# Routing straight from the un-normalised residual rows, two pairs sooner, in an attention and mixture-of-experts kernel

## The chip, the cores and the metric

The kernel runs on one core of a Trainium2 chip. The metric is the device time of one execution in microseconds, lower is better. Times before and after are medians of several executions on the same chip, and the trace is one further execution under the hardware profiler. Engines are named as the profile names them: PE (matrix), DVE (vector), ACT (scalar), POOL (GpSimd), SP (the queue that issues most transfers).

## The reference, cut to what matters

```python
x = x + xattn(layernorm(x), ctx, ctx, ...)      # mLSTM heads: decay matrix, scores, RMS-normed heads
t = layernorm(x)                                # 2048 tokens x 256
logits = t @ switch_w + switch_b                # 8 experts
route  = argmax(softmax(logits)); p = max(softmax(logits))
y = gelu(t @ w1[e] + b1[e]) @ w2[e] + b2[e]     # e = route of the token
x = x + y * p
```

`x` is 16 sequences of 128 tokens by 256; a layer norm takes the mean off a row and divides by the square root of variance + 1e-5. Below, x1 is the x after the attention, that is the rows which both the second layer norm and the last sum read.

## The kernel before

The work has four stages.

- From 0 to about 38 us: layer norm of x, transposes, gates, and the exponents of the decay matrices.
- From 38 to 133 us: attention, over 8 pairs of sequences (`PAIRS`), `attention(i)` on each engine. Beside it the expert weights come in (2 MB per expert) and are split into a high and a low half: ACT sums squares (`squares`, line 700) and writes the high part (`hi`, line 732), DVE writes the low part (`lo`, line 1252).
- To about 166 us: the last pairs' logits, then one long DVE chain that sorts tokens into 23 tiles of 128 by expert.
- The rest: the feed-forward over the 23 tiles. POOL gathers 128 rows into `row_ring` (line 628), DVE splits them in two f16 halves (`tokens`, lines 1404 and 1409), PE transposes and multiplies, ACT takes the gelu, POOL adds the results into `out` by an indirect transfer (line 641).

Each engine executes its own instructions strictly in the order written, and waits on semaphores in that order. For pair j the way from attention to logits is:

1. DVE divides the heads (`divide`, lines 1191 to 1199), ACT squares them (745), DVE sums the squares (`sum_squares`, 1207), ACT makes the scale (`rms`, 751 and 754).
2. POOL, in `residual(j)`, multiplies (567) and adds to the row (574): this signals `x1_ready`. POOL runs `residual(i - 1)` in its round i, after the query copies (586) of pair i + 1.
3. DVE takes mean and variance of x1 (`stats_x1`, 1220 and 1225), ACT turns the variance into 1/deviation (`rstd`, 672 and 674), DVE normalises (`norm_x1`, 1236): this signals `normed_ready`.
4. SP stores the normalised rows (494), PE transposes them (`turn_x1`, 945), ACT copies them out of PSUM (`x1_cols`, 739), PE multiplies by the router's weights (`route`, 933), DVE adds the bias (`take_logits`, 1241).

In `attention(i)` the DVE does `stats_x1(i - 2)` and `norm_x1(i - 3)`, PE does `turn_x1(i - 4)` and `route(i - 5)`. What is left over of this at the end, after pair 7, is written out one by one: routes of pairs 3 to 7, norms of 5 to 7.

PE's order in `attention(i)` is: `scores(i, 0)` (897, 899, 907), `route`, `sums(i)` (888), `turn_x1`, `values(i - 1, 1)` (924), `scores(i, 1)`, `values(i, 0)`. ACT's is: `decays(2i, 0)` (724), `x1_cols`, `squares(i + 1, 0)`, `hi(i, 0)`, `decays(2i + 1, 1)`, `square_heads(i - 1)`, `hi(i, 1)`, `squares(i + 1, 1)`, `rms(i - 1)`, `rstd`. DVE's is: `products(2i)` (1171), `scale(i)` (1260 to 1266), `norm_x1`, `divide(i - 1)`, `stats_x1`, `lo(i, 0)`, `products(2i + 1)`, `sum_squares(i - 1)`, `lo(i, 1)`. `idle(n, bank)` (820) are filler matmuls whose results nobody reads.

## Time and profile before

| | us |
|---|---|
| median of 3 runs | 321.32 (320.46 to 322.94) |
| profiled execution, its own time | 318.67 |
| its span, first to last instruction | 316.9 |
| mean granted clock of PE | 0.985 |

The profiled execution is 2.65 us below the median. The page gives each engine's busy time, the span in 40 slices, the chain of work that ended last, and the costliest groups. In a timeline row the columns are start, length, engine, line, operation, output<-input, shape and count, and in brackets how long the engine had been idle and what released it. Rows of several merged instructions carry a count at the end (x8). Lines of the form "A:B" give the busy time of each engine in that stretch, then PE's granted clock (1.00 is 2.4 GHz, 0.50 is 1.2 GHz), the DMA share and GB/s.

### The profile page before, as it was taken

Reading aid. Unit: us, or ns where it says so; the run is one execution under the profiler, and the core shown is the slowest. Engines: PE = TensorE matmul, PEld = TensorE weight load, DVE = VectorE, ACT = ScalarE, POOL = GpSimd, SP = SyncE. Lnnn points to the kernel's source line nnn. Section 1 sums busy time; section 2 is a strip of 40 time slices with the busy share of each in tenths; the row PEclk is TensorE's granted clock in tenths of the full one; section 3 lists DMA queues with packets and bytes.
Section 4 is the critical chain, followed back from the end, with each engine's and each line's share of the span. In section 5 each row is a group of like instructions: output and inputs, shape, how many; then the busy total and the mean of one; then the engine's idle time right before and its main releaser. Section 6 shows DMA issues by size and latency. Waiting matters only on the chain.

```text
span 316.9 us, 8221 instructions
## 1 busy us (share of the span) xinstructions
PE 286.8 (90%) x2414; PEld 200.4 (63%) x2414; DVE 244.6 (77%) x614; ACT 181.5 (57%) x353; POOL 139.0 (44%) x155
## 2 busy tenths in 40 slices
PE   7999888998979898878977999999999999999990
PEld 3997344644646565556434777777777777777750
DVE  4673575999999999976893677887887888878761
ACT  5565695999998996731200745544554554455430
POOL 7400043587356667053047215445445355242343
PEclk9999999999999999997999999999999999999996
DMA  6899499468641570103602412422213123212100
GB/s 146 297 365 340 126 331 300 144 207 290 216 137 43 186 226 28 43 33 131 200 2 81 170 35 35 66 36 38 55 27 46 41 35 45 32 20 27 19 10 0
DMA packets 30708, 36.52 MB, mean 115 GB/s; under 512 B 6016, under 2 KB 26688, under 8 KB 30544
## 3 DMA queue, kind: packets, MB, share of 16 engines
q1 hardware_dynamic: 23824, 29.80, 28.3%
q0 software_dynamic: 4416, 5.12, 9.9%
q10 hardware_dynamic: 2432, 1.11, 1.2%
q8 instruction: 23, 0.38, 0.5%
q14 instruction: 13, 0.11, 0.1%
HBM read 28.48 MB, written 8.45 MB: 117 GB/s over the span
## 4 chain that ended last, share of the span: by engine, by line
PE 57%; DVE 19%; issue 11%; DMA 5%; ACT 4%; SPq 1%; POOLq 1%; DVEq 0%; POOL 0%; ACTq 0%
PE psum L1016 21%; PE psum L1035 19%; PE psum L849 4%; DVE shared L1171 4%; DMA shared<-decay_dram 2%; PE psum L907 2%; PE psum L820 2%; PE psum L1003 2%; DVE shared L1376 2%; DVE shared L1236 1%; PE psum L933 1%; PE psum L836 1%; PE psum L924 1%; ACT weights L732 1%; ACT shared L700 1%
## 5 line engine op out<-in xcount | busy, mean ns | idle before, releaser
L804 ACT ACTIVATE shared<-psum,b_cols,gelu_scale 128x128 f32<-128x128 f32 x184 | 69.1, 456 | 82.9 <-PE psum L1016 82.9
L1016 PE MATMUL psum<-shared,weights 128*128 128x128 f16 x1104 | 93.3, 220 | 1.4 <-DVE shared L1416 1.2
L1016 PEld LDWEIGHTS psum<-shared,weights 128*128 x1104 | 77.6, 98 | 26.0 <-issue 3.1
L1035 PE MATMUL psum<-weights,shared 128*128 x368 | 87.6, 327 | 0.9
L641 POOL DMA_INDIRECT out_dram<-shared,scatter_now x23 | 41.3, 1795 | 65.8 <-DVE shared L1446 65.8
L586 POOL COPY shared<-weights 32x256 f32<-32x256 f32 x48 | 24.5, 511 | 41.9 <-PE psum L907 38.5
L1252 DVE SCALAR_TENSOR_TENSOR weights<-weights,weight_scale 128x2048 f16<-128x2048 f32 (+1 forms) x16 | 37.9, 2367 | 2.8 <-ACT weights L732 2.4
L924 PEld LDWEIGHTS psum<-shared 128*128 128x128 f32 x256 | 30.0, 192 | 9.5 <-issue 7.9
L1426 DVE SCALAR_TENSOR_TENSOR shared<-shared,hidden_scale 128x512 f16<-128x512 f32 x46 | 34.6, 751 | 1.6
L924 PE MATMUL psum<-shared 128*128 128x96 f32 x256 | 31.5, 276 | 3.6 <-DVE shared L1199 2.4
L732 ACT ACTIVATE weights<-weights,weight_scale 128x2048 f16<-128x2048 f32 (+1 forms) x16 | 32.0, 1998 | 4.6 <-DVE weight_scale L1266 4.6
L1423 DVE TENSOR_SCALAR shared<-shared,hidden_scale 128x512 f16<-128x512 f32 x46 | 22.4, 486 | 12.3 <-ACT shared L804 12.3
L700 ACT ACTIVATE shared<-weights 128x2048 f16<-128x2048 f32 (+1 forms) x16 | 30.5, 1905 | 1.5 <-DMA weights<-in_L_ffn_w_dram 1.5
L1035 PEld LDWEIGHTS psum<-weights,shared 128*128 128x128 f16 x368 | 26.7, 98 | 7.0 <-issue 1.7
L820 PE MATMUL psum<-mask,identb 128*128 128x512 bf16 x126 | 30.0, 387 | 0.0
L567 POOL TENSOR_TENSOR shared<-shared,head_rms 128x512 f32<-128x512 f32 x8 | 16.9, 2113 | 27.1 <-ACT head_rms L754 27.1
L628 POOL DMA_INDIRECT shared<-normed_dram,gather_now x19 | 20.0, 1050 | 13.9 <-DVE shared L1409 9.3
L907 PE MATMUL psum<-shared,weights 128*128 128x512 f32 x48 | 23.7, 617 | 2.2 <-DVE shared L1171 1.5
L1171 DVE SCALAR_TENSOR_TENSOR shared<-psum,shared 128x512 f32<-128x512 f32 x32 | 20.5, 679 | 4.7 <-PE psum L907 2.7
L820 PEld LDWEIGHTS psum<-mask,identb 128*128 128x128 bf16 x126 | 12.5, 101 | 12.5 <-issue 0.6
L1438 DVE SCALAR_TENSOR_TENSOR shared<-psum,y_scale,shared 128x256 f32<-128x256 f32 x23 | 11.1, 484 | 10.5 <-PE psum L1035 9.1
L724 ACT ACTIVATE shared<-psum 128x512 f32<-128x512 f32 x32 | 17.4, 587 | 2.5 <-PE psum L899 2.1
(185 smaller groups left out, 374.2 us busy)
## 6 DMA issues: line engine op xcount, KB each, us to landing
weights<-in_L_ffn_w_dram SPq DMA_DIRECT2D x16, 1024.0 KB, 7.5
rows<-in_x_dram SPq DMA_DIRECT2D x8, 256.0 KB, 6.5
shared<-in_ctx_dram SPq DMA_DIRECT2D x8, 256.0 KB, 5.8
shared<-in_ctx_dram SPq DMA_DIRECT2D x16, 128.0 KB, 2.3
normed_dram<-shared SPq DMA_DIRECT2D x8, 256.0 KB, 2.2
out_dram<-rows SPq DMA_DIRECT2D x1, 2048.0 KB, 7.9
late_dram<-weights ACTq DMA_DIRECT2D x4, 256.0 KB, 5.8
shared<-late_dram SPq DMA_DIRECT2D x4, 256.0 KB, 7.3
```

Of the source, the lines that this page charges most:

```text
L641: pool.indirect_dma_start(out=out_f, out_offset=bass.IndirectOffsetOnAxis(ap=scatter_now[:, u:u + 1], axis=0), in_=y_tile[:, u % 2, :], in ...
L700: nc.scalar.activation(junk, raw(e)[:, HALF * j:HALF * (j + 1)], ACT.Square, accum_out=partial_sums[:, j:j + 1]).then_inc(sq_done, 1)
L732: nc.scalar.activation(part(e, W1HI + HALF * h, HALF), raw(e)[:, HALF * h:HALF * (h + 1)], ACT.Copy, scale=scale_of(e, h)).then_inc(hi_rea ...
L804: ins = nc.scalar.activation(hidden[:, q, P * c:P * (c + 1)], hidden_ps[q][c // 4][:, P * (c % 4):P * (c % 4 + 1)], ACT.Gelu_apprx_tanh, b ...
L820: nc.tensor.matmul(psum[:, bank, :], stationary, moving, start=True, stop=True)
L907: nc.tensor.matmul(score_ps[k], columns_at(b)[:, D + P * k:D + P * (k + 1)], q_diag[:, b % 2, G * P * k:G * P * (k + 1)], start=True, stop ...
L924: last = nc.tensor.matmul(target, decay[:, q, P * h:P * (h + 1)], moving, start=True, stop=True)
L1016: last = nc.tensor.matmul(hidden_ps[q][c // 4][:, P * (c % 4):P * (c % 4 + 1)], part(e, w_at + F * k + P * c, P), tok_cols[:, q, P * (KC * ...
L1035: last = nc.tensor.matmul(out_, hid16[:, q, FC * P * j + P * c:FC * P * j + P * (c + 1)], w, start=(c == 0 and j == 0), stop=(c == FC - 1 ...
L1171: nc.vector.scalar_tensor_tensor(half, score_ps[k], HD ** -0.5, half, ALU.mult, ALU.mult).then_inc(product_ready, 1)
L1252: nc.vector.scalar_tensor_tensor(part(e, W1LO + HALF * h, HALF), raw(e)[:, HALF * h:HALF * (h + 1)], scale_of(e, h), part(e, W1HI + HALF * ...
L1426: nc.vector.scalar_tensor_tensor(hid16[:, q, FC * P + a:FC * P + b], hidden[:, q, a:b], hidden_scale[:, ds(e, 1)], hid16[:, q, a:b], ALU.m ...
```

## The change

The router no longer reads normalised rows. With m the mean and r the reciprocal deviation of a row, ((x1 - m) r) W = r (x1 (W - column mean of W)), since the centred weights give zero on a constant row. So:

- PE sums the columns of the router's weights (two matmuls against ones), DVE subtracts 1/256 of them from the weights (`centred_ready`). PE waits for it before the attention.
- `turn_x1(j)` transposes x1 itself and waits on `x1_ready` in place of `normed_ready`. It moves from `attention(j + 4)` to `attention(j + 2)`; `x1_cols` moves with it, `route(j)` and `take_logits(j)` from `attention(j + 5)` to `attention(j + 3)`.
- `norm_x1` is gone. `take_logits` is two instructions that multiply by r and add the bias.
- Each row of `rows` is 258 words: mean and variance are written behind the row, ACT turns the variance into r in place, and SP stores 258 words per token to `x1_dram`.
- The gathers fetch 258 words, and `tokens` has one instruction more, which normalises the tile's rows into `token_rows`, and one more wait.
- DVE and ACT run all 8 pairs written out; before, pairs 5 and 6 were a loop.
- The end after pair 7 has fewer steps left and other fillers.

The orders of POOL and of everything else in ACT's and PE's `attention` stay.

```diff
-        rows = sb("rows", [P, B, D])
+        rows = sb("rows", [P, B, RW])          # RW = D + 2
@@ SP
-                sp.wait_ge(normed_ready, j + 1)
-                sp.sem_inc(waited[2], 1)
-                sp.dma_start(normed_dram...[at(2 * j, 2)]..., normed_of(j)).then_inc(normed_stored, 16)
+                sp.wait_ge(rstd_ready, PAIRS + j + 1)
+                sp.dma_start(x1_dram...[at(2 * j, 2)]..., rows[:, at(2 * j, 2), :]).then_inc(x1_rows_stored, 16)
@@ ACT
-                last = moments[:, :, 1]
+                last = moments[:, :, 1] if has(i, 0, PAIRS) else rows[:, 2 * (i - PAIRS):2 * (i - PAIRS) + 2, D + 1]
@@ ACT attention
-                if has(i, 4, PAIRS):
-                    x1_cols(i - 4)
+                if has(i, 2, PAIRS):
+                    x1_cols(i - 2)
@@ ACT after the last pair
-            x1_cols(PAIRS - 4)
+            rstd(2 * PAIRS - 2)
+            x1_cols(PAIRS - 2)
             square_heads(PAIRS - 1)
             rms(PAIRS - 1)
-            x1_cols(PAIRS - 3)
-            rstd(2 * PAIRS - 2)
-            x1_cols(PAIRS - 2)
+            x1_cols(PAIRS - 1)
             rstd(2 * PAIRS - 1)
-            x1_cols(PAIRS - 1)
@@ PE ahead of the attention
+            for k in range(KC):
+                last = nc.tensor.matmul(csum_ps, ones32[:], router_w[:, k, 0:E], start=(k == 0), stop=(k == KC - 1))
+            last.then_inc(csum_done, 1)
...
             pe.wait_ge(b1_sums_ready, 1)
+            pe.wait_ge(centred_ready, 1)
@@ PE
             def turn_x1(j):
-                pe.wait_ge(normed_ready, j + 1)
+                pe.wait_ge(x1_ready, j + 1)
...
-                                                   normed_of(j)[:, q, P * k:P * (k + 1)], ident[:])
+                                                   row(2 * j + q, P * k, P), ident[:])
@@ PE attention
-                if has(i, 5, PAIRS):
-                    route(i - 5)
+                if has(i, 3, PAIRS):
+                    route(i - 3)
                 if has(i, 1, PAIRS):
                     sums(i).then_inc(logits_done, 1)
-                if has(i, 4, PAIRS):
-                    turn_x1(i - 4)
+                if has(i, 2, PAIRS):
+                    turn_x1(i - 2)
                 if has(i, 1, PAIRS):
                     values(i - 1, 1)
@@ PE after the last pair
-            for j, n in zip(range(PAIRS - 5, PAIRS), (0, 4, 7, 4, 4)):
+            for j, n, m in ((PAIRS - 3, 0, 0), (PAIRS - 2, 2, 5), (PAIRS - 1, 2, 0)):
                 idle(n, 0)
-                pe.wait_ge(logits_read, j + 5)
+                pe.wait_ge(logits_read, j + 3)
                 route(j).then_inc(logits_done, 1)
                 if j + 1 < PAIRS:
+                    idle(m, 0)
                     turn_x1(j + 1)
@@ DVE
+            dve.wait_ge(csum_done, 1)
+            for k in range(KC):
+                centred = nc.vector.scalar_tensor_tensor(router_w[:, k, 0:E], csum_ps, -1.0 / D, router_w[:, k, 0:E],
+                                                         ALU.mult, ALU.add)
+            centred.then_inc(centred_ready, 1)
...
-                    ins = nc.vector.bn_aggr(moments[:, q, :], stat6[:, q, :])
+                    ins = nc.vector.bn_aggr(row(2 * j + q, D, 2), stat6[:, q, :])
...
-            def norm_x1(j):
...
             def take_logits(j):
-                return nc.vector.tensor_tensor(...)
+                dve.wait_ge(rstd_ready, PAIRS + j + 1)
+                for q in range(2):
+                    b = 2 * j + q
+                    ins = nc.vector.scalar_tensor_tensor(logits[:, b, :], logit_ps[:, GW * q:GW * q + E],
+                                                         row(b, D + 1, 1), router_bias[:], ALU.mult, ALU.add)
+                return ins
@@ DVE attention and after the last pair
-                if has(i, 3, PAIRS):
-                    norm_x1(i - 3)
...
-            peeled(dve, attention, 0, 5, PAIRS - 1, PAIRS)
+            for i in range(PAIRS):
+                attention(i)
             divide, sum_squares = after_heads(PAIRS - 1)
-            late_logits(PAIRS - 5)
-            norm_x1(PAIRS - 3)
+            late_logits(PAIRS - 3)
+            stats_x1(PAIRS - 2)
             divide()
             sum_squares()
-            late_logits(PAIRS - 4)
-            stats_x1(PAIRS - 2)
-            norm_x1(PAIRS - 2)
-            late_logits(PAIRS - 3)
-            stats_x1(PAIRS - 1)
-            norm_x1(PAIRS - 1)
             late_logits(PAIRS - 2)
             scales()
+            stats_x1(PAIRS - 1)
             late_logits(PAIRS - 1)
@@ DVE tokens
-                nc.vector.tensor_scalar(tok16[:, q, 0:D], row_ring[:, u, :], TOKEN_SCALE, None,
+                if not (isinstance(s, int) and s < 1):
+                    dve.wait_ge(tok_ready, s)
+                nc.vector.tensor_scalar(token_rows, row_ring[:, u, 0:D], row_ring[:, u, D:D + 1],
+                                        row_ring[:, u, D + 1:D + 2], ALU.subtract, ALU.mult).then_inc(tok_normed, 1)
+                dve.wait_ge(tok_normed, s + 1)
+                nc.vector.tensor_scalar(tok16[:, q, 0:D], token_rows, TOKEN_SCALE, None,
                                         ALU.mult).then_inc(tok_step, 1)
```

## Rows read from the trace of the kernel before

**Rows 1.** The page: busy time of each engine.
```profile
PE 286.8 (90%) x2414; PEld 200.4 (63%) x2414; DVE 244.6 (77%) x614; ACT 181.5 (57%) x353; POOL 139.0 (44%) x155
```

**Rows 2.** Busy time by stretch: five pairs, first and sum.
```profile
62.20:73.60 11.40, 10.68 (x58) 6.61 (x58) 11.08 (x23) 11.06 (x16) 8.62 (x11) 1.00 0.76 269
...
sum 61.40, PE 54.47 PEld 33.68 DVE 59.22 ACT 57.30 POOL 40.52; mean PE 10.89 PEld 6.74 DVE 11.84 ACT 11.46 POOL 8.10
```

**Rows 3.** Timeline of POOL, residuals of pairs 0, 1, 5 and 7.
```profile
63.37 1.26 POOL L574 TENSOR_TENSOR rows<-rows,shared 128x512 f32<-128x512 f32 x1 [0.18 <-POOL shared L567]
...
72.56 2.05 POOL L567 TENSOR_TENSOR shared<-shared,head_rms 128x512 f32<-128x512 f32 x1 [1.74 <-ACT head_rms L754]
74.79 1.26 POOL L574 TENSOR_TENSOR rows<-rows,shared 128x512 f32<-128x512 f32 x1 [0.18 <-POOL shared L567]
...
121.96 2.60 POOL L567 TENSOR_TENSOR shared<-shared,head_rms 128x512 f32<-128x512 f32 x1 [0.45 <-ACT head_rms L754]
124.73 1.26 POOL L574 TENSOR_TENSOR rows<-rows,shared 128x512 f32<-128x512 f32 x1 [0.18 <-POOL shared L567]
...
142.66 1.30 POOL L574 TENSOR_TENSOR rows<-rows,shared 128x512 f32<-128x512 f32 x1 [0.18 <-POOL shared L567]
```

**Rows 4.** Timeline of PE in pair 7: transposes and values.
```profile
123.01 0.63 PE L945 MATMUL psum<-ident,shared 128*128 128x128 f32 x4
123.48 1.92 PE L924 MATMUL psum<-shared 128*128 128x96 f32 x16
```

**Rows 5.** Timeline of DVE, pairs 2, 3 and the last low-half split.
```profile
64.58 0.23 DVE L1191 SCALAR_TENSOR_TENSOR head_norm<-psum,exp_negmax 128x8 f32<-128x8 f32 x2
...
66.28 0.74 DVE L1220 BATCH_NORM_STATS2 stat<-rows 128x6 f32<-128x256 f32 x2
...
67.33 2.32 DVE L1252 SCALAR_TENSOR_TENSOR weights<-weights,weight_scale 128x2048 f16<-128x2048 f32 x1
69.56 1.28 DVE L1171 SCALAR_TENSOR_TENSOR shared<-psum,shared 128x512 f32<-128x512 f32 x2
70.76 0.67 DVE L1207 TENSOR_REDUCE head_rms<-shared 128x16 f32<-128x512 f32 x1
71.36 2.34 DVE L1252 SCALAR_TENSOR_TENSOR weights<-weights,weight_scale 128x2048 f16<-128x2048 f32 x1
...
75.99 0.80 DVE L1236 TENSOR_SCALAR shared<-rows,moments 128x256 f32<-128x256 f32 x2
...
133.37 2.34 DVE L1252 SCALAR_TENSOR_TENSOR weights<-weights,weight_scale 128x2048 f16<-128x2048 f32 x1
```

**Rows 6.** Timeline of ACT in pair 5, and the last squared heads.
```profile
111.22 0.60 ACT L739 ACTIVATE shared<-psum 128x512 f32<-128x512 f32 x1 [0.23 <-PE psum L945]
...
115.53 1.06 ACT L724 ACTIVATE shared<-psum 128x512 f32<-128x512 f32 x2
...
139.36 0.63 ACT L745 ACTIVATE shared<-shared 128x512 f32<-128x512 f32 x1 [2.46 <-DVE shared L1199]
```

**Rows 7.** Busy time by stretch, one microsecond each, with PE's granted clock.
```profile
47.00:48.00 1.00, 0.00 (x0) 0.00 (x0) 1.00 (x1) 0.15 (x2) 1.00 (x1) 1.00 0.20 56
140.00:141.00 1.00, 0.09 (x1) 0.00 (x0) 0.98 (x3) 0.26 (x1) 0.00 (x0) 1.00 0.00 0
...
143.00:144.00 1.00, 0.03 (x1) 0.00 (x0) 1.00 (x1) 0.00 (x0) 1.00 (x2) 0.79 0.00 0
```

**Rows 8.** Timeline of PE after the last pair: transposes of pairs 6 and 7.
```profile
144.18 1.12 PE L945 MATMUL psum<-ident,shared 128*128 128x128 f32 x4 [1.15 <-DVE shared L1236]
...
147.76 0.60 PE L945 MATMUL psum<-ident,shared 128*128 128x128 f32 x4
```

**Rows 9.** Timeline of PE ahead of the attention: a sum against ones.
```profile
35.61 0.39 PE L881 MATMUL psum<-b_partial,ones 128*128 128x8 f32 x2 [0.47 <-DVE b_partial L1159]
```

**Rows 10.** Timeline of DVE: first step of the sorting chain.
```profile
150.48 0.28 DVE L1326 TENSOR_REDUCE shared<-logits 128x16 f32<-128x128 f32 x1
```

**Rows 11.** Who waited for whom in the feed-forward, 172 to 300 us.
```profile
DVE shared L1438 <- PE psum L1035: 9.1, 20, 0.8
```

More of the change, by code:

```diff
@@ L380, in in_fours @@
                 body(s, s % 4)
-        def normed_of(j):
-            return squared.rearrange("p (q d) -> p q d", q=2) if isinstance(j, int) and j == PAIRS - 2 else normed
         class TileExperts:
@@ L517, in _ @@
             sp.wait_ge(x1_ready, PAIRS)
-            sp.dma_start(out.rearrange("b s d -> s b d"), rows[:, :, :]).then_inc(x1_stored, 16)
+            sp.dma_start(out.rearrange("b s d -> s b d"), rows[:, :, 0:D]).then_inc(x1_stored, 16)
             sp.wait_ge(row_in[3], 16)
@@ L572, in residual @@
                 pool.sem_inc(waited[1], 1)
-                two = rows[:, at(2 * j, 2), :]
+                two = rows[:, at(2 * j, 2), 0:D]
                 nc.gpsimd.tensor_tensor(two, two, heads, ALU.add).then_inc(x1_ready, 1)
@@ L1213, in stats_x1 @@
             def stats_x1(j):
-                if not (isinstance(j, int) and j == 0):
+                if j >= 1:
                     dve.wait_ge(moments_done, PAIRS + j)
-                    dve.wait_ge(normed_ready, j)
                 dve.wait_ge(x1_ready, j + 1)
-                dve.sem_inc(waited[0], 1)
                 for q in range(2):
@@ L1222, in stats_x1, with take_logits @@
                 dve.wait_ge(stats_done, PAIRS + j + 1)
[L1223 removed]
                 for q in range(2):
[L1225 removed]
+                    ins = nc.vector.bn_aggr(row(2 * j + q, D, 2), stat6[:, q, :])
                 ins.then_inc(moments_done, 1)
[L1228 removed]
+            def take_logits(j):
                 dve.wait_ge(rstd_ready, PAIRS + j + 1)
[L1230 to L1234 removed]
                 for q in range(2):
[L1236 to L1244 removed]
+                    b = 2 * j + q
+                    ins = nc.vector.scalar_tensor_tensor(logits[:, b, :], logit_ps[:, GW * q:GW * q + E],
+                                                         row(b, D + 1, 1), router_bias[:], ALU.mult, ALU.add)
+                return ins
             def late_logits(j):
[L1247 removed]
+                dve.wait_ge(logits_done, j + 4)
                 take_logits(j).then_inc(logits_read, 1)
@@ L1257, in scale @@
                 dve.wait_ge(logits_done, i + 1)
-                if has(i, 5, PAIRS):
-                    take_logits(i - 5)
+                if has(i, 3, PAIRS):
+                    take_logits(i - 3)
                 nc.vector.tensor_copy(square_sums[:, at(i, 1), :].rearrange("p a j -> p (a j)"),
@@ L1303, in _ @@
             lo(0, 0)
[L1304 removed]
+            for i in range(PAIRS):
+                attention(i)
             divide, sum_squares = after_heads(PAIRS - 1)
[L1308 to L1309 removed]
+            late_logits(PAIRS - 3)
+            stats_x1(PAIRS - 2)
             divide()
             sum_squares()
[L1312 to L1317 removed]
             late_logits(PAIRS - 2)
             scales()
+            stats_x1(PAIRS - 1)
             late_logits(PAIRS - 1)
[L1323 removed]
+            dve.wait_ge(logits_read, PAIRS + 3)
             by_tile = lambda v: v.rearrange("p (b e) -> p b e", e=E)
```

50 lines of the change are left out of this document (19 added, 31 removed).

## The prediction

> **What bounds the kernel now.** I read the page first: PE and DVE are the busiest engines over the span [rows 1], but the change lies almost wholly in the attention, so I read that stage by stretches. There a pair takes 12.3 us (61.40 / 5), of which DVE is busy 11.84, ACT 11.46, PE 10.89 and POOL 8.10 [rows 2]. DVE sets the pace and ACT is close behind, so a new wait of more than about half a microsecond in the loop has nowhere to hide. Then I read the timelines of POOL, PE, DVE and ACT for the places which the change couples [rows 3 to 6], then the end after pair 7 [rows 7, 8, 10], the start [rows 9] and the waits of the feed-forward [rows 11].
>
> **The wait that the loop gets.** What matters is when `x1_ready` comes. Residual(5) ends at 124.73 + 1.26 = 125.99 [rows 3]. In the same pair, 7, PE is at its transposes at 123.01 [rows 4]. Before, these were for pair 3 and waited for nothing. Now they are for pair 5, and PE would stand there for 3.0 us. The same holds in every pair from 2 to 7, six times. Behind the waiting transposes on PE are `values(i - 1, 1)`, whose end frees DVE's `divide`, and `scores(i, 1)`; on ACT, `x1_cols` waits for the transposes, with `squares`, `hi(i, 0)` and `decays(2i + 1)` behind it.
>
> The wait doesn't fade away, because what it holds up leads to the next residual. From x1_ready of one pair to that of the next, DVE's branch is:
>
> - transposes 0.47 (123.01 to 123.48), values 1.92 [rows 4], hand-over 0.1;
> - divide 1.70 (64.58 to 66.28), statistics 1.05 (to 67.33), lo(i, 0) 2.23 (to 69.56), products 1.20 (to 70.76), sum_squares 0.60 (to 71.36) [rows 5];
> - from the start of lo(i, 1) at 71.36 [rows 5] to the end of the residual, 74.79 + 1.26 = 76.05 [rows 3]: 4.69. POOL's multiply starts at 72.56 but ends only 0.9 us after DVE's lo, which runs to 73.70; so I keep it tied to lo;
> - hand-over 0.05.
>
> Sum: 14.0 us. With the longer multiply of pair 5 (2.60 for 2.05, rows 3) and lo's stretched by POOL's copies it is 14.3; I take 14.15. ACT's branch is shorter: transposes and hand-over 0.6, then from x1_cols at 111.22 to the decays at 115.53 it takes 4.3 [rows 6], so hi(i, 0) is done 4.9 us after x1_ready, when DVE gets to lo(i, 0) after 0.47 + 1.92 + 0.1 + 1.70 + 1.05 = 5.2.
>
> Before, the five steps from x1_ready of pair 0 (63.37 + 1.26 = 64.63) to that of pair 5 (125.99) took 61.4 us [rows 3]. Now they take 5 x 14.15 = 70.8: **+9.4** (8.7 to 10.1). The saved norm_x1, 0.72 to 0.80 per pair [rows 5], and the dearer take_logits fall into DVE's new idle time of some 2.5 us before divide: 0.
>
> In pair 7, from x1_ready(5) to the start of lo(7, 1), the new chain needs 0.47 + 1.92 + 0.1 + 1.70 + 1.05 + 2.23 + 1.20 + 0.60 = 9.3; before it was 133.37 [rows 5] - 125.99 = 7.4: **+1.9**.
>
> **PE's clock.** PE works 10.9 us per pair [rows 2], so in a pair of 14.15 it idles some 3 us, nearly all in one piece ahead of the transposes. In the trace an almost empty microsecond at 47 leaves the granted clock at 1.00, but within the one from 143 to 144 (mean 0.79) it falls from 2.4 to 1.2 GHz, after an idle stretch from 140 on and in another of 1.15 [rows 7, 8]. The transposes that follow take 1.12 instead of 0.60 [rows 8]. The new gap lies between these two cases. One fall costs at least 0.5 (the transposes alone) and at most about 2.5 (transposes and values at half the clock, 0.47 + 1.92 again). I take a fall in three pairs of six at 1.5: **+4.5**, bounds 0 and 15.
>
> A rule for this is in the Trainium skill, "TensorE: Matmul & The Clock Gate", section "HAM oscillation — how this bites in real kernels": where every pass of a loop has a long wait in the matmul stream, the clock is given back and taken away in every pass. By that rule the fall would come six times, which is a rival below with its own time; the trace has shown the fall after two gaps close together, not yet in a loop.
>
> **The end after pair 7.** Measured from t, the start of lo(7, 1): before, the logits are complete and the sorting chain starts at 150.48 [rows 10], t + 17.1. Now: x1_ready(6) at t + 4.7 to 4.9; statistics 1.05, now ahead of divide; divide 1.70; from the squaring of the heads to the end of residual(7), 142.66 + 1.30 - 139.36 = 4.60 [rows 3, 6]; transposes 0.60 [rows 8]; ACT's copy 0.60 [rows 6]; the route 1.1, estimated as 8 matmuls at the pace of the values (16 in 1.92 [rows 4]) with its drain; taking the logits and hand-overs 0.3. That is t + 14.9, **-2.2** at full clock. PE waits again ahead of the last transposes for almost 3 us, and at half clock transposes and route cost 0.5 and 0.9 more: -0.8. I take **-1.5**. rstd(7) runs on ACT beside the route; the store of `out` is issued some 2 us before the sort and has the 16 us of the sort to land.
>
> **Start and feed-forward.** The column sums are two matmuls like the one at 35.61 (0.39 with its load [rows 9]), then two small DVE operations and a wait of PE: 0.6 us ahead of the first scores. The next exponents' transfer is then issued later, but it queues behind 2 MB of weights, so part is covered: **+0.3** (0 to 0.6). In the feed-forward `tokens` gains one instruction like norm_x1's, 0.80 / 2 = 0.40 [rows 5]. Once, ahead of the first tile, it is on the path: **+0.4**. In the 23 tiles DVE has waited 20 times for PE at line 1438, 9.1 us together [rows 11], 0.45 each time, and as long again for ACT; this covers 0.40. If that cover is gone it costs 23 x 0.40 = 9.2. The two more words per gathered row (1032 bytes for 1024) go with transfers that are four tiles ahead; I put them at nothing.
>
> **Sum.** 9.4 + 1.9 + 4.5 - 1.5 + 0.3 + 0.4 = +15.0. The profiled execution took 318.67 (span 316.9), which gives 333.7; the median is 2.65 higher, 321.32, and the forecast for it is **336.3**.
>
> **The rivals.**
>
> - The clock holds. For: full clock over an empty microsecond at 47 [rows 7], and one gap, not two. Then 9.4 + 1.9 - 2.2 + 0.7 = +9.8: 331.1.
> - The clock falls in every pair, at about 2 us each: 9.4 + 1.9 + 12 - 0.8 + 0.7 = +23.2: 344.5.
> - The wait is partly absorbed. DVE is idle more, so POOL's copies and its multiply meet less of its work; if the residual came 1.2 us sooner after lo's start, the step would be 12.95. Then 64.8 - 61.4 + 1.9 - 1.5 + 0.7 = +4.5: 325.8. Against: the multiply overlaps just that lo, which nothing moves.
> - Faster: the loop keeps its pace and the shorter end pays. DVE gains 0.72 - 0.16 = 0.56 in each of five pairs, 2.8 in all, and 2.2 at the end, against 0.7 spent: 321.3 - 4.3 = 317.0. Its place is the transposes in pairs 2 to 7, its price PE's wait there. It decides once the wait is under about 1 us, DVE's 0.44 of idle [rows 2] with the 0.56 gained; the trace puts it at 3.0 [rows 3, 4].
> - DVE becomes the bound of the feed-forward, +9.2 on top of the forecast: 345.5. Against: its idle time per tile.
>
> **How the numbers follow.** Forecast (two to four falls) 0.48; clock holds 0.22; falls everywhere 0.13; partly absorbed 0.06; faster 0.06; feed-forward 0.05. The predicted time is that of the first, 336.3. The range starts below the case of a holding clock, with the pitch at its lower bound, and reaches into the case of falls in every pair: 329.5 to 345. It leaves out the two cheap cases and the last. What a measurement here can tell from no change is about 1%, 3.2 us: faster by more 0.06, within 0.02 (an absorbed wait at its best), slower 0.92.
>
> **What would show it.** In the profile after: PE idle for about 3 us, released by POOL's add, ahead of the transposes in pairs 2 to 7; residuals ending 14.0 to 14.3 us apart (more where the clock fell); DVE idle some 2.5 us ahead of its divide; about 15 us from the start of the last lo to the sort; the feed-forward's length as before within 1 us. I am wrong if the residuals stay 12.3 apart, and the size is wrong if the granted clock stays at 1.00 over the attention or is at 0.50 in each pair.

## The result and the profile after

| | before | after |
|---|---|---|
| median, us | 321.14 (320.46 to 322.94) | 336.56 (334.63 to 337.75) |
| profiled execution, its own time | 318.67 | 336.01 |
| its span | 316.9 | 334.2 |
| mean granted clock of PE | 0.985 | 0.948 |

The ratio is 1.046 (1.0401 to 1.0518): the change makes the kernel slower by 15.4 us. The profiled executions differ by 17.3, because that of before was shorter than every other execution of its kernel. Here and below, medians are over all executions of a kernel, while ratios, given with a 95% interval, leave out those more than 1.5% above its fastest, so that they are not quite the quotients of the medians.

First the page of after: engine totals (busy us, share of the span, instructions) and two groups of its fifth part (busy us, mean ns, then the idle time ahead and its releaser).

```profile
PE 295.1 (88%) x2408; PEld 207.0 (62%) x2408; DVE 247.4 (74%) x631; ACT 180.9 (54%) x353; POOL 135.5 (41%) x155
...
L567 POOL TENSOR_TENSOR shared<-shared,head_rms 128x512 f32<-128x512 f32 x8 | 12.9, 1610 | 23.5 <-ACT head_rms L754 23.4
L948 PE MATMUL psum<-ident,rows 128*128 128x128 f32 x32 | 5.7, 305 | 17.7 <-POOL rows L574 17.7
```

PE is busy 8.3 us longer than in [rows 1] with six matmuls fewer, so part of it ran at half the clock. And a group of 5.7 us of work, the transposes of x1, has 17.7 us of waiting ahead of it, all for POOL's add. That is the wait that the change put there.

The next view is POOL's timeline, its adds alone (start, length). They end the residuals of pairs 0 to 5. Rows 3 has the same instruction before.

```profile
65.44 1.18 POOL L574 TENSOR_TENSOR rows<-rows,shared 128x512 f32<-128x512 f32 x1 [0.18 <-POOL shared L567]
...
80.84 1.18 POOL L574 TENSOR_TENSOR rows<-rows,shared 128x512 f32<-128x512 f32 x1 [0.18 <-POOL shared L567]
...
94.66 1.18 POOL L574 TENSOR_TENSOR rows<-rows,shared 128x512 f32<-128x512 f32 x1 [0.18 <-POOL shared L567]
...
108.49 1.18 POOL L574 TENSOR_TENSOR rows<-rows,shared 128x512 f32<-128x512 f32 x1 [0.18 <-POOL shared L567]
...
122.31 1.18 POOL L574 TENSOR_TENSOR rows<-rows,shared 128x512 f32<-128x512 f32 x1 [0.18 <-POOL shared L567]
...
138.80 1.18 POOL L574 TENSOR_TENSOR rows<-rows,shared 128x512 f32<-128x512 f32 x1 [0.18 <-POOL shared L567]
```

The steps are 15.40, 13.82, 13.83, 13.82 and 16.49 us, 73.36 in all, for 61.36 before (64.63 to 125.99, [rows 3]). Three of them are the same to a hundredth, and the two long ones have something on top. Equal steps alone say little: before, two steps were 12.30 both, with DVE busy nearly throughout. What points to a closed cycle is equal steps with no engine full, as the next view shows.

The busy times of the three equal steps (PE, PEld, DVE, ACT, POOL, then clock, DMA share, GB/s) stand against [rows 2]:

```profile
82.02:95.84 13.82, 11.36 (x62) 7.42 (x62) 10.90 (x25) 11.42 (x16) 7.46 (x10) 1.00 0.59 199
95.84:109.67 13.83, 11.36 (x62) 7.42 (x62) 10.92 (x25) 11.43 (x16) 7.47 (x11) 1.00 0.24 75
109.67:123.49 13.82, 11.36 (x62) 7.43 (x62) 10.91 (x25) 11.42 (x16) 7.46 (x10) 1.00 0.49 158
```

No engine is full any more: ACT, the busiest, has 2.4 us to spare in 13.82, PE and DVE more. Before, DVE was busy 11.84 of 12.3.

One of those steps on PE, DVE, ACT and POOL, with the links of the cycle:

```profile
109.72 0.66 PE L948 MATMUL psum<-ident,rows 128*128 128x128 f32 x4 [2.47 <-POOL rows L574]
110.22 1.92 PE L927 MATMUL psum<-shared 128*128 128x96 f32 x16
```

```profile
112.18 0.24 DVE L1200 SCALAR_TENSOR_TENSOR head_norm<-psum,exp_negmax 128x8 f32<-128x8 f32 x2 [2.48 <-PE psum L927]
...
113.89 0.74 DVE L1227 BATCH_NORM_STATS2 stat<-rows 128x6 f32<-128x256 f32 x2
114.67 0.25 DVE L1231 BATCH_NORM_AGGREGATE rows<-stat 128x2 f32<-128x6 f32 x2
114.83 2.35 DVE L1249 SCALAR_TENSOR_TENSOR weights<-weights,weight_scale 128x2048 f16<-128x2048 f32 x1
117.10 1.28 DVE L1180 SCALAR_TENSOR_TENSOR shared<-psum,shared 128x512 f32<-128x512 f32 x2
118.29 0.68 DVE L1216 TENSOR_REDUCE head_rms<-shared 128x16 f32<-128x512 f32 x1
118.89 2.34 DVE L1249 SCALAR_TENSOR_TENSOR weights<-weights,weight_scale 128x2048 f16<-128x2048 f32 x1
```

```profile
112.80 1.99 ACT L732 ACTIVATE weights<-weights,weight_scale 128x2048 f16<-128x2048 f32 x1
```

```profile
120.65 1.48 POOL L567 TENSOR_TENSOR shared<-shared,head_rms 128x512 f32<-128x512 f32 x1 [1.86 <-ACT head_rms L754]
122.31 1.18 POOL L574 TENSOR_TENSOR rows<-rows,shared 128x512 f32<-128x512 f32 x1 [0.18 <-POOL shared L567]
```

PE waits 2.47 us for the add, transposes, computes the values; DVE, idle for 2.48, divides, takes statistics, splits the low half, reduces, splits again; POOL multiplies and adds until 123.49, and PE is released again. Nowhere between is there room.

Where the 17.3 us lie, between fixed points of the two traces (x1_ready(j) is the end of POOL's add for pair j, lo(7, 1) the start of the last low-half split, gather_u the last DVE step ahead of the gathers):

| stretch | before | after | difference | predicted |
|---|---|---|---|---|
| to x1_ready(0) | 64.63 | 66.62 | +2.0 | +0.3 |
| x1_ready(0) to x1_ready(5) | 61.36 | 73.36 | +12.0 | +9.4, and +4.5 for the clock |
| x1_ready(5) to lo(7, 1) | 7.38 | 9.33 | +1.95 | +1.9 |
| lo(7, 1) to the sort | 17.1 | 16.3 | -0.8 | -1.5 |
| sort, to the end of gather_u | 15.3 | 15.3 | 0 | 0 |
| gather_u to first up-projection | 6.54 | 7.26 | +0.7 | +0.4 |
| feed-forward | 144.6 | 146.0 | +1.4 | 0 |

### The profile page after: what moved, and what is told of

Read it like the earlier page. It is cut to its first block, busy times and chain, and to the rows that moved or that the text cites. A ratio compares the mean times of both kernels' runs of the same rounds, so it can differ in the third digit from the quotient of the medians.

```text
span 334.2 us, 8109 instructions
## 1 busy us (share of the span) xinstructions
PE 295.1 (88%) x2408; PEld 207.0 (62%) x2408; DVE 247.4 (74%) x631; ACT 180.9 (54%) x353; POOL 135.5 (41%) x155
## 4 chain that ended last, share of the span: by engine, by line
PE 56%; DVE 12%; ACT 8%; POOL 6%; DMA 6%; issue 6%; POOLq 1%; DVEq 0%; SPq 0%; ACTq 0%
PE psum L1020 19%; PE psum L1039 18%; PE psum L927 4%; PE psum L848 4%; POOL shared L567 3%; PE psum L910 3%; ACT shared L700 3%; ACT weights L732 2%; POOL rows L574 2%; DMA shared<-decay_dram 2%; DMA shared<-late_dram 2%; PE psum L948 2%; PE psum L1007 1%; DVE shared L1367 1%; PE psum L902 1%
## 5 line engine op out<-in xcount | busy, mean ns | idle before, releaser
L586 POOL COPY shared<-weights 32x256 f32<-32x256 f32 x48 | 26.9, 560 | 56.9 <-PE psum L910 53.9
L1249 DVE SCALAR_TENSOR_TENSOR weights<-weights,weight_scale 128x2048 f16<-128x2048 f32 x16 | 37.6, 2347 | 2.4 <-ACT weights L732 2.4
L927 PEld LDWEIGHTS psum<-shared 128*128 128x128 f32 x256 | 32.6, 203 | 5.1 <-issue 4.4
L927 PE MATMUL psum<-shared 128*128 128x96 f32 x256 | 33.1, 286 | 0.3 <-DVE shared L1180 0.3
L732 ACT ACTIVATE weights<-weights,weight_scale 128x2048 f16<-128x2048 f32 x16 | 31.9, 1996 | 2.4 <-DVE weight_scale L1263 2.4
L700 ACT ACTIVATE shared<-weights 128x2048 f16<-128x2048 f32 x16 | 30.5, 1905 | 3.1 <-PE psum L891 3.1
L628 POOL DMA_INDIRECT shared<-x_dram,gather_now x19 | 20.3, 1071 | 17.3 <-DVE shared L1405 10.0
L910 PE MATMUL psum<-shared,weights 128*128 128x512 f32 x48 | 25.5, 656 | 0.0
L567 POOL TENSOR_TENSOR shared<-shared,head_rms 128x512 f32<-128x512 f32 x8 | 12.9, 1610 | 23.5 <-ACT head_rms L754 23.4
L948 PE MATMUL psum<-ident,rows 128*128 128x128 f32 x32 | 5.7, 305 | 17.7 <-POOL rows L574 17.7
L819 PEld LDWEIGHTS psum<-mask,identb 128*128 128x128 bf16 x116 | 12.4, 109 | 13.4 <-issue 3.8
```

Source lines behind the costliest of these rows:

```text
L586: nc.gpsimd.tensor_copy(q_diag[own, b % 2, :].rearrange("p (k c) -> p k c", k=KC)[:, :, P * g:P * (g + 1)], columns_at(b)[own, 0:D].rearra ...
L700: nc.scalar.activation(junk, raw(e)[:, HALF * j:HALF * (j + 1)], ACT.Square, accum_out=partial_sums[:, j:j + 1]).then_inc(sq_done, 1)
L732: nc.scalar.activation(part(e, W1HI + HALF * h, HALF), raw(e)[:, HALF * h:HALF * (h + 1)], ACT.Copy, scale=scale_of(e, h)).then_inc(hi_rea ...
L819: nc.tensor.matmul(psum[:, bank, :], stationary, moving, start=True, stop=True)
L910: nc.tensor.matmul(score_ps[k], columns_at(b)[:, D + P * k:D + P * (k + 1)], q_diag[:, b % 2, G * P * k:G * P * (k + 1)], start=True, stop ...
L927: last = nc.tensor.matmul(target, decay[:, q, P * h:P * (h + 1)], moving, start=True, stop=True)
```

## The experiments

The kernels ran in three groups, beside the kernel before on the same chip, whose medians were 322.35, 322.2 and 322.16. "Step" below is the time from one POOL add to the next.

**The wait alone.** One line is added to the kernel before; nothing else of the change is there.

```diff
 PE attention
+                if has(i, 2, PAIRS):
+                    pe.wait_ge(x1_ready, i - 1)
                 if has(i, 4, PAIRS):
                     turn_x1(i - 4)
```

> The kernel before with one wait more and nothing else: in pairs 2 to 7 TensorE waits for x1_ready of the pair two back, at the place where the changed kernel's transposes stand. Theory A (the wait sets a new cycle from residual to residual): the five steps between residuals go from 12.3 to 13.8 us each, +7.8, pair 7 costs +1.9, the end after pair 7 keeps its 17.1 us, and falls of the clock add 0 to 6: 331 to 337. Rival B (the loss comes from the changed kernel's other edits, the rows of 258 words, the column sums, the extra instruction per tile): 321 to 322.

Measured 338.47 (336.88 to 342.06), ratio 1.0456 (1.0388 to 1.0524). A loss as large as that of the change is there without the change. The profiled execution, at 342.06 the longest of its five, had a mean clock of 0.931. Its PE rows, where each has a wait for POOL's add:

```profile
67.19 3.00 PE L924 MATMUL psum<-shared 128*128 128x96 f32 x16 [2.85 <-POOL rows L574]
81.93 2.03 PE L924 MATMUL psum<-shared 128*128 128x96 f32 x16 [1.50 <-POOL rows L574]
95.53 1.12 PE L945 MATMUL psum<-ident,shared 128*128 128x128 f32 x4 [3.53 <-POOL rows L574]
112.27 0.66 PE L945 MATMUL psum<-ident,shared 128*128 128x128 f32 x4 [0.69 <-POOL rows L574]
126.92 1.11 PE L945 MATMUL psum<-ident,shared 128*128 128x128 f32 x4 [2.74 <-POOL rows L574]
145.30 0.66 PE L945 MATMUL psum<-ident,shared 128*128 128x128 f32 x4 [2.66 <-POOL rows L574]
```

The shortest step is 13.60. The transposes with 1.12 and the values with 3.00 ran at half the clock. It came out a little above the 331 to 337 expected, which already had the unchanged end in it; the executions had mean clocks of 0.931 to 0.948, which points to a clock dearer than the 0 to 6 us allowed for it. That the ratio is so close to that of the change is in part chance: this kernel keeps the longer end and lacks what the change costs in the feed-forward.

**Fillers in the gap.** After, with 10 filler matmuls ahead of the wait, so that PE works while it waits. The fillers write the PSUM bank that ACT's copy of x1 reads, hence the second wait, for the copy of the pair before.

```diff
                 if has(i, 2, PAIRS):
+                    if i >= 3:
+                        pe.wait_ge(ncols_ready, i - 2)
+                    idle(10, 6)
                     turn_x1(i - 2)
```

> The changed kernel with ten filler matmuls (2.2 us at full clock) ahead of each of the six waiting transposes, so that TensorE is busy while it waits. Theory A: the granted clock stays at 1.00 in the loop, the steps are all 13.8 us, the cycle itself stays: 331 to 334. Rival C (the falling clock is the whole loss and the wait is hidden): steps back at 12.3, 321 to 324. Rival D (the clock matters nothing): 336 to 337.

Measured 331.29 (331.18 to 335.03), ratio 1.0297 (1.021 to 1.0384), mean clock of the profiled execution 0.971. PE's row at the same place:

```profile
105.70 2.32 PE L819 MATMUL psum<-mask,identb 128*128 128x512 bf16 x10
108.31 0.66 PE L948 MATMUL psum<-ident,rows 128*128 128x128 f32 x4 [0.29 <-POOL rows L574]
```

Steps: 13.83, 13.82, 13.83, 13.82, 14.47. So the cycle does not care whether PE is busy or idle while it waits, and what the falling clock costs is about 336.56 - 331.29 = 5.3 us, with executions of either kernel some 3 to 4 us apart. This splits the loss into its two parts. The last step, 14.47 at full clock, has 0.65 that is neither; **a third buffer** comes back to it.

**One pair later.** All steps of x1 on PE and ACT are kept, but one pair later in the loop. After the last pair the order and the fillers follow suit.

```diff
 PE attention
-                if has(i, 3, PAIRS):
-                    route(i - 3)
+                if has(i, 4, PAIRS):
+                    route(i - 4)
...
-                if has(i, 2, PAIRS):
-                    turn_x1(i - 2)
+                if has(i, 3, PAIRS):
+                    turn_x1(i - 3)
 ACT attention
-                if has(i, 2, PAIRS):
-                    x1_cols(i - 2)
+                if has(i, 3, PAIRS):
+                    x1_cols(i - 3)
 DVE: take_logits likewise; after the last pair divide and sum_squares ahead of stats_x1
```

> The changed kernel with transposes, copies, routes and logits one pair later (transposes of i-3, route of i-4), and in the end after pair 7 the heads divided ahead of the statistics. Theory A: x1_ready has come long before TensorE is at the transposes, nothing waits, steps are 12.0 to 12.3 us, the end after pair 7 takes some 13.5 us in place of 17.1, start and feed-forward cost about 2: 317 to 320. Rival B (the other edits cost): 325 or more.

Measured 315.98 (313.89 to 318.17), ratio 0.9763 (0.9692 to 0.9833): the wait is gone and the kernel is faster than before. Steps 11.23, 11.41, 11.23, 11.22, 12.85. All else of the change, the centred weights, the wider rows, the normalisation by tile, is in this kernel, so none of it is what costs the 15 us.

**Same pair, behind the values.** `turn_x1(i - 2)` stays in `attention(i)`, but as its last step on PE; on ACT `x1_cols` goes behind `hi(i, 1)` (not in the cut below).

```diff
 PE attention
-                if has(i, 2, PAIRS):
-                    turn_x1(i - 2)
                 if has(i, 1, PAIRS):
                     values(i - 1, 1)
                 scores(i, 1)
                 values(i, 0)
+                if has(i, 2, PAIRS):
+                    turn_x1(i - 2)
```

> The changed kernel with the same pairs, but the transposes stand behind TensorE's values(i,0) at the end of the pair, and ScalarE's copy behind hi(i,1). Theory A (it is the place in TensorE's order that costs, not the distance in pairs): steps of 12.0 to 12.4 us, end after pair 7 as in the changed kernel (16.3): 319 to 323. Rival E (two pairs are too few wherever the transposes stand): steps stay above 13 us, 330 or more.

Measured 316.42 (315.22 to 319.24), ratio 0.9786 (0.9722 to 0.9849). Better than the 319 to 323 expected. Its steps are 11.23, 11.22, 11.23, 11.63 and 12.84, 58.15 in all for 61.36 before: 3.2 gained in the loop, where the prediction's rival "faster" had 2.8. More came behind it: x1_ready(5) to lo(7, 1) took 6.13 for 7.38, and from there to the sort 16.3 for 17.1. The busy times of a stretch as long as a step, columns as above:

```profile
85.40:96.60 11.20, 11.20 (x63) 7.36 (x62) 10.60 (x25) 11.14 (x17) 7.62 (x11) 1.00 0.74 238
```

Here PE is busy for the whole 11.20, ACT for 11.14 and DVE for 10.60. The bound moved from DVE to PE, with ACT next to it. Against the middle steps before (12.30 and 12.31) that is 1.1 us less, twice the 0.56 that norm_x1 less the dearer logits is worth. Two DVE operations show where DVE gained the rest. In the kernel before (from its execution below), the second of them is normalisation, and the first has 128x2 elements and takes 1.01 us:

```profile
77.01 1.01 DVE L1266 TENSOR_SCALAR weight_scale<-exponent 128x2 int32<-128x2 int32 x1
77.93 0.80 DVE L1236 TENSOR_SCALAR shared<-rows,moments 128x256 f32<-128x256 f32 x2
```

and the same operation in **behind**:

```profile
90.60 0.18 DVE L1263 TENSOR_SCALAR weight_scale<-exponent 128x2 int32<-128x2 int32 x1
```

In the first, POOL's add ran from 76.73 to 77.99, and DVE's small operation ended with it at 78.02. In the second the shorter pass has shifted the two against each other: the add ran from 89.56 to 90.75, and the operation met only its last 0.15 us. That is 0.8 us less on DVE. One pass earlier it started at 79.22 under the end of an add and took 0.33.

**The kernel before once more**, for a look at the start. In the profile after, x1_ready(0) had come 2.0 us late, of which the column sums could explain half a microsecond.

> The kernel before, profiled once more. In the first profile the clock held ahead of the attention, in the changed kernel, with the wait alone and with the fillers it fell there at 50 us (four score matmuls took 3.5 to 3.7 us for 1.98). Theory F (that fall belongs to the start of every one of these kernels and the first profile was one of the executions without it): the score matmuls at 50 us take 3.5 us in at least one of the further executions' clocks, and a span near 320 goes with a mean clock of 0.97. Rival G (the column sums cause the fall): this profile is again like the first, clock 0.985, 317.

Measured 322.34, clock 0.971. One stretch of it and the matmuls in that place, then the same of after:

```profile
50.00:51.00 1.00, 1.00 (x2) 0.50 (x2) 0.00 (x0) 0.60 (x1) 0.00 (x0) 0.50 1.02 422
```

```profile
50.28 3.18 PE L907 MATMUL psum<-shared,weights 128*128 128x512 f32 x4
```

```profile
50.00:51.00 1.00, 1.00 (x2) 0.50 (x2) 0.00 (x0) 0.83 (x2) 0.00 (x0) 0.57 0.99 406
```

```profile
50.17 3.65 PE L910 MATMUL psum<-shared,weights 128*128 128x512 f32 x4
```

The clock falls at about 50 us in the kernel before too, where in the profile that the prediction read it had held, and x1_ready(0) came at 65.09 + 1.27 = 66.36, 1.7 us later than in that profile. So most of the +2.0 in the table need not be the change's. The reverse case is on record too: **behind and a shorter end**, further down, has the column sums and an unchanged start, and in its profile the clock held at 50 us:

```profile
50.07 1.99 PE L910 MATMUL psum<-shared,weights 128*128 128x512 f32 x4
```

```profile
63.67 1.18 POOL L574 TENSOR_TENSOR rows<-rows,shared 128x512 f32<-128x512 f32 x1 [0.18 <-POOL shared L567]
```

There x1_ready(0) came at 64.85, 0.2 after the 64.63 of the first profile. By these two profiles the sums cost 0.2 us at this point when the clock holds.

**No column sums.** After, with the two matmuls, the two DVE operations and the wait for them taken out.

> The changed kernel without the column sums and their subtraction, with TensorE's wait for them gone too; the router's weights are not centred, so the logits lack that part. Theory F: the first scores start 0.5 to 0.6 us sooner and nothing more: 335.5 to 336.5. Rival G (the sums cost the 2 us of the start): 334 to 334.8.

Measured 339.24 (335.48 to 341.01), ratio 1.0451 (1.0393 to 1.0509), mean clocks 0.924 to 0.951. That is above the 335.5 to 336.5 expected, though it does less work. In its profile, with a clock of 0.934, four of five steps are long (15.43, 15.14, 13.82, 15.42, 16.48), where in that of after two are. Nothing as small as the price of the sums can be read out of executions that spread over 5.5 us; the 0.2 above is the better figure.

**Between the values and the scores.** How much of the cycle hangs on the place of the transposes on PE alone? They go behind `values(i - 1, 1)`; `x1_cols` stays where it is on ACT.

```diff
-                if has(i, 2, PAIRS):
-                    turn_x1(i - 2)
                 if has(i, 1, PAIRS):
                     values(i - 1, 1)
+                if has(i, 2, PAIRS):
+                    turn_x1(i - 2)
                 scores(i, 1)
```

> The changed kernel with the transposes one place further back in TensorE's order: behind values(i-1,1), ahead of scores(i,1); ScalarE's copy stays. VectorE's divide no longer waits for the transposes, ScalarE's copy still does. Cycle by ScalarE's branch, from the changed kernel's rows: transposes and hand-over 0.7, then from the copy's start to the residual's start 10.1 and the residual 1.05 + 0.18 + 1.18 with hand-overs 0.1: 13.3 us in place of 13.8, so 5 x 0.5 = 2.5 us off and something for fewer falls of the clock: 331 to 334. Rival H (the heads behind the transposes carry the whole cycle): steps of 11.3 us, 318 to 322.

Measured 330.07 (329.17 to 331.96), ratio 1.0257 (1.0208 to 1.0306). Steps 13.83, 14.38, 13.82, 13.83, 13.83, where I had expected 13.3: a miss. DVE's divide no longer waits, but look one line further, and at ACT:

```profile
111.28 0.25 DVE L1231 BATCH_NORM_AGGREGATE rows<-stat 128x2 f32<-128x6 f32 x2
114.02 2.35 DVE L1249 SCALAR_TENSOR_TENSOR weights<-weights,weight_scale 128x2048 f16<-128x2048 f32 x1 [2.49 <-ACT weights L732]
```

```profile
109.61 0.60 ACT L739 ACTIVATE shared<-psum 128x512 f32<-128x512 f32 x1 [2.33 <-PE psum L948]
110.10 1.90 ACT L700 ACTIVATE shared<-weights 128x2048 f16<-128x2048 f32 x1
...
111.99 1.99 ACT L732 ACTIVATE weights<-weights,weight_scale 128x2048 f16<-128x2048 f32 x1
```

The wait has only moved: ACT stands at `x1_cols`, `hi(i, 0)` is late behind it, and lo(i, 0) on DVE waits 2.49 us for that. The cycle has two branches of the same length, one through PE and DVE and one through ACT, and the one through ACT alone keeps it at 13.83. The expected 13.3 had counted POOL's multiply at 1.05; in these steps it runs beside DVE's lo and takes 1.48. It seems to follow that **behind** needs both its moves, but a kernel that moves only ACT's copy was not run. The profiled execution (330.32) is 5.7 us shorter than that of after: 2.0 in the last pair (the step from pair 5 to 6 is 11.93 for 13.94) and 3.7 in the loop (69.69 for 73.36), where one step was long instead of two.

**Behind, and a shorter end.** As **behind**; after the last pair DVE divides and sums the squares ahead of `stats_x1(6)`, ACT copies x1 ahead of `rstd`, the small operations of `scales()` go behind the start of the sort, and PE has other fillers.

```diff
 DVE after the last pair
             late_logits(PAIRS - 3)
-            stats_x1(PAIRS - 2)
             divide()
             sum_squares()
+            stats_x1(PAIRS - 2)
             late_logits(PAIRS - 2)
-            scales()
             stats_x1(PAIRS - 1)
             late_logits(PAIRS - 1)
 ...
+            scales()
             dve.wait_ge(route_ready, 1)
```

> The transposes behind values(i,0) as in the run of that kind, and the end after pair 7 put in another order: the heads of pair 7 are divided ahead of the statistics of pair 6, ScalarE squares them ahead of the deviation of pair 6, the ten small operations of the feed-forward's scales go behind the sort, where VectorE waits 3.4 us for the first gathered rows, and TensorE has 16 fillers ahead of the last transposes. Theory A: steps stay at 11.2 us, the end after pair 7 takes 12.8 to 13.8 us in place of 16.3: 313 to 315. Rival I (the end isn't bound by this order but by the residual of pair 7 on GpSimd, which nothing moves): 315.5 to 317.

Measured 313.95 (311.96 to 316.52), ratio 0.9757 (0.9712 to 0.9802). From lo(7, 1) at 129.29 to the sort at 142.69 it takes 13.4 us for 16.3 in **behind**, as expected. Part of that is the clock, which was down in the end of **behind** and at full level in this one.

**Raw tokens.** After, with the normalisation of each tile left out, for the terms of the feed-forward.

> The changed kernel without the instruction that normalises a tile's rows and its two waits: the feed-forward works on rows that are not normalised. Theory A (it is on the path once, ahead of the first tile, and hidden in the other tiles): from the release of the gathers to the first up-projection 6.5 us in place of 7.3, the tiles as long as in the changed kernel to within 0.5: 335.5 to 336.3. Rival J (it also delays each tile a little; the changed kernel's feed-forward was 1.4 us longer): 333.5 to 335.

Measured 337.34 (334.02 to 338.88), ratio 1.0459 (1.0392 to 1.0527), at mean clocks of 0.927 to 0.950; after had 0.941 to 0.955. That is above both ranges expected. The time shows nothing, again since the falling clock in the attention spreads it by 5 us. From gather_u to the first up-projection it took 6.57 us for 7.26 in after, as expected: the normalisation costs 0.7 there. The waits of DVE (total, times, longest, in us) do show something. In after, over 188 to 316 us:

```profile
DVE shared L1434 <- PE psum L1039: 7.3, 18, 0.7
DVE shared L1419 <- ACT shared L803: 3.4, 7, 1.6
```

In this kernel, over 190 to 318 us:

```profile
DVE shared L1414 <- ACT shared L803: 10.6, 23, 0.7
DVE shared L1429 <- PE psum L1039: 8.8, 20, 0.8
```

Without the normalisation DVE waits 19.4 us, with it 10.7: 8.7 less, against 21 instructions in that stretch at 0.41, 8.5 us. The added work is paid out of DVE's idle time; of the 23 waits for ACT, 7 are left.

**A third buffer.** The fifth step, from pair 4 to pair 5, is longer in **fillers**, **one pair later** and **behind** (14.47, 12.85, 12.84), at full clock too. POOL's query copies of the last sequences (line 586) wait there for columns that SP loads late. In after:

```profile
135.07 1.97 POOL L586 COPY shared<-shared 32x256 f32<-32x256 f32 x3 [5.98 <-DMA shared<-late_dram]
```

and SP's issue of that load:

```profile
132.26 0.34 SPq L457 DMA_DIRECT2D shared<-late_dram  x1
```

The load waits for scores, which wait for PE. In **fillers** POOL waited there 3.77 us for the late columns, and in the kernel before it was idle for 2.70 us until 116.00, while the load issued at 109.6 took 6.3 us to land. So **behind and a shorter end** gets three buffers in place of two, and the loads go sooner: that for sequence 14 in pair 4, that for 15 one wait earlier.

```diff
-        late_cols = r([2, 2 * D])
+        late_cols = r([3, 2 * D])
 SP
                 if b < LATE + 2:
                     sp.wait_ge(late_stored, 16 * (B - LATE))
-                else:
-                    sp.wait_ge(scores_done, KC * (b - 1))
+                elif b == LATE + 3:
+                    sp.wait_ge(scores_done, KC * (b - 2))
 ...
+                    if i == 4:
+                        late_load(LATE + 2)
                     if 2 * i >= LATE + 2:
-                        late_load(2 * i)
+                        late_load(2 * i + 1)
```

> The kernel with the transposes behind and the end in another order, and in the space that the normalised rows left a third buffer for the last sequences' columns, so that the load for sequence 14 goes out in pair 4 and that for 15 one wait sooner. In the run without it the step between the residuals of pairs 4 and 5 was 13.0 us against 11.2 to 11.4 of the others, with GpSimd's copies waiting for that load. Theory K (the load's landing is the cause): this step falls to 11.2 to 11.5 and the kernel takes 1.5 us less, 311.5 to 313. Rival L (something else in that pair, such as the loads that run then): the step stays at 13, 313.5 to 315.

Measured 313.21 (311.81 to 316.71), ratio 0.9704 (0.9665 to 0.9743). That step fell from 13.02 to 11.87, so the load was most of its excess, but the one behind it rose from 10.74 to 11.62, and a quarter of a microsecond is the whole gain. The time lies between what the two theories expected, and against 313.95 with a spread of 5 us the two kernels can't be told apart. Both are 2.4 to 3% under the kernel before and 7% under the change as it was made.

## Why the prediction was right, and where it was not

**The mechanism.** Right. PE's ordered wait for `x1_ready` closes a cycle from one residual to the next. The wait alone gave the loss, and moving the step behind independent work, with all else of the change kept, took it away and more. Its two main signs are there: PE idle ahead of the transposes (2.4 to 2.8 us in five pairs and 1.95 in the last, where I said about 3), DVE idle 2.48 ahead of its divide. Three other signs missed their sizes: the residuals' distance, the end and the feed-forward, below.

**The total.** Forecast 336.3, measured 336.56; that they are so close is partly luck. Of the profiles' 17.3 us, 1.7 can be put to the one short execution of before, which leaves 15.6 against 15.0 forecast. The loop gave 12.0 where I had 13.9, and the stretches behind pair 7 (end, first tile, feed-forward) came out 2.4 dearer than I had them. The two largely cancel.

**The pace.** I took 14.15 within 14.0 to 14.3; the steps are 13.82, below the lower end. Five of them make 7.75 more than before, not 9.4. Item by item: POOL's add took 1.18 for 1.26 in [rows 3]; the second lo started at 118.89 and the add ended at 123.49, 4.60 for 4.69; the statistics took 0.94 for 1.05, the hand-over to the divide 0.04 for 0.1; the longer multiply of pair 5 did not come back (1.48). The sum of 14.0 was 0.2 off; raising it for stretched instructions was the larger mistake. What I called ACT's slack isn't there either: hi(i, 0), in the step above, ended at 114.79 and lo(i, 0) began at 114.83. I had 4.9 against 5.2; they are 5.12 and 5.16. It made no difference to the time here, and it decided **between the values and the scores**.

**The clock.** I took three falls in six pairs at 1.5 us, +4.5; **fillers** gave 5.3 for the whole kernel. The size was near, the parts were not. In the profile after the clock fell in two of the six loop passes. One is at 67, after a gap of 2.82: the values took 3.53 for 1.92. The other is at 125, under two microseconds after a gap of 2.47; the transposes behind that gap still ran at full clock, the scores took 3.75 at half clock. It also fell once more after the loop (the transposes at 161.30 took 1.12, as in [rows 8]). The two steps are 15.40 + 16.49 - 2 x 13.82 = 4.25 longer than the others. Of that, 0.65 is in the fifth step of **fillers** at full clock too, so the falls cost 3.6: 1.58 in the first, 2.0 in the second, where PE's delay also delayed the load of the late columns. That dependence, a slow PE, late scores, a late load, a late copy on POOL, I had not followed, and I had nothing for the 0.65. At least another 1.0 of the clock's price lies in the end (16.3, and 15.3 in **fillers**, where it was down for a shorter time).

**Pair 7.** +1.9 predicted, +1.95 measured (139.98 to 149.31).

**The end.** I took -1.5, with -0.8 if the clock is down, and it was down from 156 to 166 (the route took 2.00 at 163.19, for 1.03 in the loop). The profiles differ by -0.8. With the clock down I had priced -2.2 + 1.4 = -0.8: the case was priced and not taken. The figure leans on the short profile of before, though: in its other execution the same stretch took 18.3 for 17.1.

**The start.** The term was +0.3 and the profile shows +2.0. The price of the sums was near: the first scores are about 0.9 late, 0.4 of which was there before the sums, and with the clock held x1_ready(0) is 0.2 late (64.85). The rest is the clock at 50 us, which falls in the kernel before too. I had read one profile at 0.985 as the usual case, and most executions of that kernel had 0.970 to 0.978. The offset of 2.65 that I added at the end covers such executions, so the forecast of the median did not lack the 1.7.

**The feed-forward.** For the first tile +0.4 was said and +0.7 measured: the new instruction takes 0.41, and as there are two tokens tiles ahead of PE, the second one's counts in part. For the tiles, 0 was said for a cover of DVE waits, and the waits show this cover used. The stretch itself is 1.4 us longer. The four profiled executions without the normalisation (before twice, **the wait alone**, **raw tokens**) had 144.6 to 145.0 there, the eight with it 144.9 to 146.6, in the mean 0.85 more. So part of the 1.4 seems to be the normalisation's; the ranges overlap, and no run settles how much.

**What I priced at nothing and isn't.** The saved `norm_x1`. Inside the cycle it is worth nothing, as said. In a loop without the cycle the middle steps are 1.1 us shorter, where the rival "faster" had 0.56: that rival missed the small operation that POOL's add now holds up less. Over five steps the longer last one takes part of it back.

**The rivals.** The clock holds (331.1): not so, but it is what **fillers** built, at 331.29. Falls in every pair (344.5): the Trainium skill, "TensorE: Matmul & The Clock Gate", section "HAM oscillation — how this bites in real kernels", has a loop with a long wait give the clock back in every pass. Here the trace agrees in part: it fell in two of six passes with almost equal gaps, and the four executions of after with clocks of 0.955, 0.948, 0.941 and 0.942 took 334.63, 336.01, 337.12 and 337.75. Partly absorbed (325.8): it took the residual 1.2 us sooner after lo's start; it came 0.09 sooner. DVE as the bound of the feed-forward: no, although little of its cover is left.

## What to carry to other kernels

Engines execute in order, so a consumer moved ahead of the point where its producer is ready stops all that is queued behind it; if the producer of the next pass is among this, the wait becomes a cycle and sets the pace of the loop, at 13.82 us here where the busiest engine had 11.4 of work. To find it, follow the path from the awaited signal back to itself and compare its length with the loop's pace, on every engine that queues behind the wait: taking one branch of two off the wait left the steps at 13.83. The remedy is the place: the same step behind independent work, or one pass later, turned +4.6% into -2.1 and -2.4%.

## What the runs showed of the hardware

- GpSimd's multiply (line 567) took from 1.05 to 2.60 us for the same 128x512 elements, depending on DVE. With no lo beside it, it took 1.05. When it started under a lo of DVE (two SBUF inputs, 2.34 us) it ended about 0.9 after lo did, whenever it had started: 120.65 + 1.48 = 122.13 in the step shown, with lo's end at 121.23. Two cases from **a third buffer**, the first without, the second under a lo that ran from 130.87 to 133.21:

```profile
121.46 1.05 POOL L567 TENSOR_TENSOR shared<-shared,head_rms 128x512 f32<-128x512 f32 x1 [2.35 <-ACT head_rms L754]
...
131.69 2.43 POOL L567 TENSOR_TENSOR shared<-shared,head_rms 128x512 f32<-128x512 f32 x1 [7.83 <-ACT head_rms L754]
```

  The Trainium skill, "SBUF — State Buffer", section "🔬 SBUF: two separate sides", describes the port pair that the two share as an exclusive lock for whole instructions. These ends agree with it to 0.15 us: after lo the multiply took 0.9, where with no lo it takes 1.05.
- The reverse was seen too: a DVE operation of 128x2 elements that took 0.17 at its shortest took 1.01 when it came under POOL's add, and ended with it (above).
- GpSimd's add over `rows` took 1.26 to 1.28 us in the loop with rows of 256 words, and 1.18 to 1.20 with 258 words, in every profile with the one and with the other. Why was not tested.
- The clock fell after single gaps of 2.82 and 2.47 us in PE's work and held after three of 2.41 to 2.47 in the same execution. Fillers in the gaps brought its mean from 0.948 to 0.971 and the median down by 5.3 us. One profile is therefore a poor baseline for a term of one or two microseconds: between two profiled executions of the kernel before x1_ready(0) moved by 1.7.
